# Weights as one stream of contiguous blocks, single steps for both x tiles in front, half banks for transposed x, and new orders

## What was changed

The weights lie in DRAM as one array in the order in which they are loaded, each block contiguous, with one row of it for each partition (before: columns of one wide matrix, or two rows of a matrix for each partition). The steps of the layer norm become single instructions and those of both tiles alternate; the centring of both tiles moves from VectorE to ScalarE, and the transposed x goes to halves of four banks, with a semaphore for each half. The high part of tile 0's x moves to VectorE. The `warm` steps between the transposes are gone (15 in front stay). The `up` products go by halves of the contraction. And all orders are new; the one output tile is stored as 384 and 128 columns instead of 256 and 256.

```diff
-OUT_PARTS = [(0, 0, 512), (1, 0, 256), (1, 256, 512)]
+OUT_PARTS = [(0, 0, 512), (1, 0, 384), (1, 384, 512)]
 LOADS = [
-    ('x', 0), ('x', 1), ('w', 0, 0), ('w', 0, 1), ('w', 1), ('d', 0), ('w', 2), ('w', 3),
...
-    ('bit', 1, 3), ('d', 3), ('d', 4), ('bit', 2, 0), ('d', 5), ('d', 6), ('d', 8), ('d', 7),
-    ('bit', 2, 1), ('bit', 2, 3), ('bit', 2, 2), ('d', 9), ('bit', 2, 4),
+    ('x', 0), ('x', 1), ('w', 0, 0), ('w', 0, 1), ('w', 2), ('w', 1), ('d', 0), ('bit', 0, 1),
...
+    ('d', 3), ('bit', 1, 3), ('w', 10), ('bit', 2, 0), ('bit', 2, 1), ('d', 6), ('bit', 2, 4), ('d', 5),
+    ('bit', 2, 2), ('bit', 2, 3), ('d', 9), ('d', 8), ('d', 7),
 ]
 PE_ORDER = [
-    ('xt', 0), ('warm', 4), ('xt', 1), ('warm', 2), ('up', 0), ('xqt', 0), ('up', 1), ('up', 2),
...
-    ('down', 7), ('down', 8), ('bp', 0), ('bp', 1), ('down', 9), ('bp', 2), ('down', 10), ('bp', 3),
-    ('bp', 4), ('down', 11), ('down', 12), ('down', 13), ('bp', 5), ('down', 14), ('down', 15), ('bd', 0),
+    ('xt', 0, 0), ('xt', 0, 1), ('xt', 1, 0), ('xt', 1, 1), ('up', 0), ('up', 1), ('xqt', 0), ('up', 2),
...
+    ('down', 7), ('bp', 0), ('down', 8), ('bp', 1), ('down', 9), ('bp', 2), ('down', 10), ('bp', 3),
+    ('down', 11), ('bp', 4), ('down', 12), ('bp', 5), ('down', 13), ('down', 14), ('down', 15), ('bd', 0),
     ('down', 16), ('q8t', 1, 0), ('q8t', 1, 1), ('bd', 1), ('bd', 2),
 ]
 ACT_ORDER = [
...
-    ('bit_sum', 1, 3), ('d_hi', 3), ('h_hi', 3), ('d_hi', 4), ('h_hi', 4), ('silu', 9), ('round', 1, 0), ('round', 1, 1),
-    ('d_hi', 5), ('bit_sum', 2, 0), ('d_hi', 6), ('h_hi', 5), ('d_hi', 7), ('relu', 0), ('sq', 0), ('relu', 1),
-    ('sq', 1), ('bit_sum', 2, 1), ('relu', 2), ('sq', 2), ('bit_sum', 2, 2), ('d_hi', 8), ('bit_sum', 2, 3), ('bit_sum', 2, 4),
-    ('relu', 3), ('sq', 3), ('relu', 4), ('round', 2, 0), ('sq', 4), ('round', 2, 1), ('relu', 5), ('d_hi', 9),
-    ('sq', 5), ('q8cp', 1, 0),
+    ('d_hi', 5), ('silu', 8), ('bit_sum', 2, 1), ('bit_sum', 2, 2), ('bit_sum', 2, 3), ('bit_sum', 2, 4), ('silu', 9), ('d_hi', 6),
+    ('relu', 0), ('sq', 0), ('h_hi', 4), ('round', 2, 0), ('relu', 1), ('sq', 1), ('d_hi', 7), ('round', 2, 1),
+    ('relu', 2), ('sq', 2), ('d_hi', 8), ('relu', 3), ('sq', 3), ('relu', 4), ('sq', 4), ('h_hi', 5),
+    ('d_hi', 9), ('relu', 5), ('sq', 5), ('q8cp', 1, 0),
 ]
 DVE_ORDER = [
...
-    ('d_lo', 8), ('h_lo', 5), ('q8', 0), ('bit_means', 2), ('b_prod', 3), ('q8c', 0), ('round', 2, 2), ('b_max', 3),
-    ('clip', 2, 0), ('round', 2, 3), ('b_prod', 4), ('clip', 2, 1), ('b_max', 4), ('clip', 2, 2), ('round', 2, 4), ('clip', 2, 3),
-    ('b_prod', 5), ('clip', 2, 4), ('b_max', 5), ('d_lo', 9), ('b_scale', 1), ('q8', 1), ('out_scale', 0), ('q8c', 1),
+    ('bn', 0), ('aggr', 0), ('vq', 0), ('bn', 1), ('r0', 0), ('aggr', 1), ('sd', 0), ('rs', 0),
+    ('vq', 1), ('dg', 0), ('r0', 1), ('sd', 1), ('rs', 1), ('dg', 1), ('x_hi', 0, 0), ('w_lo', 0, 0),
+    ('x_hi', 0, 1), ('x_lo', 1, 0), ('x_lo', 0, 0), ('x_lo', 0, 1), ('x_lo', 1, 1), ('w_lo', 0, 1), ('w_lo', 1), ('w_lo', 2),
...
+    ('f_prod', 8), ('f_prod', 9), ('bit_means', 2), ('d_lo', 6), ('b_prod', 0), ('round', 2, 2), ('h_lo', 4), ('clip', 2, 0),
+    ('b_max', 0), ('b_prod', 1), ('round', 2, 3), ('b_max', 1), ('d_lo', 7), ('clip', 2, 1), ('b_prod', 2), ('b_max', 2),
+    ('round', 2, 4), ('d_lo', 8), ('b_scale', 0), ('clip', 2, 2), ('q8', 0), ('clip', 2, 3), ('q8c', 0), ('b_prod', 3),
+    ('clip', 2, 4), ('b_max', 3), ('b_prod', 4), ('b_prod', 5), ('b_max', 4), ('out_scale', 0), ('b_max', 5), ('h_lo', 5),
+    ('d_lo', 9), ('b_scale', 1), ('q8', 1), ('q8c', 1), ('add_float', 0), ('add_bit', 0), ('q8cp', 1, 1), ('add_float', 1),
 ]
...
-                sp.dma_start(raw_pair(p), w_all[:, lo:lo + P_COLS[p]]).then_inc(got_w[p], 16)
+                sp.dma_start(raw_pair(p), block("w", p)).then_inc(got_w[p], 16)
...
+            def centred(t):
+                act.wait_ge(mean_ready, t + 1)
+                nc.scalar.activation(xc[:, t, :], xin[:, t, :], ACT.Identity, bias=mv[:, t, 0:1], scale=-1.0).then_inc(xc_ready[t], 1)
...
+            def x_transposes(t, h):
+                pe.wait_ge(xc_ready[t], 1)
+                pe.wait_ge(diag_ready[t], 1)
+                for k in range(2):
+                    lo = P * (2 * h + k)
+                    ins = nc.tensor.matmul(XT_BANKS[t][h][:, P * k:P * (k + 1)], xc[:, t, lo:lo + P], dg[:, t, :],
                                            start=True, stop=True)
```

More of the change, by code:

```diff
@@ L62 @@
-    ('sq', 5), ('q8cp', 1, 0),
+    ('root', 0), ('xc', 0), ('x_abs', 0), ('root', 1), ('w_hi', 0, 0), ('xc', 1), ('idb',), ('w_hi', 0, 1),
+    ('x_hi', 1, 0), ('x_hi', 1, 1), ('w_hi', 1), ('x_abs', 1), ('w_hi', 2), ('tables',), ('d_hi', 0), ('w_hi', 3),
+    ('silu', 0), ('bit_sum', 0, 0), ('bit_sum', 0, 1), ('h_hi', 0), ('w_hi', 4), ('t_hi', 0), ('t_hi', 1), ('w_hi', 5),
+    ('d_hi', 1), ('silu', 1), ('xqT_copy', 0), ('silu', 2), ('xqT_copy', 1), ('bit_sum', 0, 2), ('w_hi', 6), ('t_hi', 2),
@@ new lines @@
+    ('silu', 3), ('d_hi', 2), ('bit_sum', 0, 3), ('t_hi', 3), ('bit_sum', 1, 0), ('w_hi', 7), ('bit_sum', 1, 1), ('silu', 4),
+    ('h_hi', 1), ('bit_sum', 1, 2), ('w_hi', 8), ('silu', 5), ('w_hi', 9), ('d_hi', 3), ('bit_sum', 1, 3), ('w_hi', 10),
+    ('silu', 6), ('d_hi', 4), ('round', 1, 0), ('silu', 7), ('round', 1, 1), ('h_hi', 2), ('bit_sum', 2, 0), ('h_hi', 3),
+    ('d_hi', 5), ('silu', 8), ('bit_sum', 2, 1), ('bit_sum', 2, 2), ('bit_sum', 2, 3), ('bit_sum', 2, 4), ('silu', 9), ('d_hi', 6),
@@ L67 @@
[L67 to L71, removed]
@@ L85, in spans, with block_shape, bass_kernel @@
     return [(o, min(step, n - o)) for o in range(0, n, step)]
-def bass_kernel(nc, x, w_all, w_down, w_bg, w_bu, w_bd, consts, out):
+KC = HID // P
+F_TILES = spans(FFN, P)
+NF = len(F_TILES)
+FP = list(range(NF))
+FP.insert(S_AT, "s")
+I_CHUNKS = spans(BIT, P)
+NI = len(I_CHUNKS)
+NM = SERIES + 1
+D_ROWS = [P] * NM + [n for _, n in F_TILES]
+P_ROWS = [P if j == "s" else F_TILES[j][1] for j in FP]
+P_COLS = [2 * KC * n for n in P_ROWS]
+def block_shape(what, n, k=0):
+    if what == "w":
+        return P, P_COLS[n] if n else P_COLS[0] // 2
+    if what == "d":
+        return D_ROWS[DG[n][0]], HID * DG[n][1]
+    if n == DOWN:
+        c0, c1 = DOWN_CHUNKS[k]
+        return I_CHUNKS[c0][1], HID * (c1 - c0)
+    return P, BIT
+BLOCKS = [b for b in LOADS if b[0] != "x"]
+BLOCK_AT = {}
+STREAM = 0
+for _b in BLOCKS:
+    BLOCK_AT[_b] = STREAM
+    STREAM += block_shape(*_b)[0] * block_shape(*_b)[1]
+def bass_kernel(nc, x, stream, consts, out):
     TOK, H = x.shape
[L90 to L93, removed]
+    G = SERIES
+    I = BIT
     TT = TOK // P
[L95 to L99, removed]
     I_PAD = NI * P
@@ L102, in bass_kernel @@
     NC = len(B_COLS)
-    NM = G + 1
     ND = NM + NF
-    assert TT == 2 and H == 512 and consts.shape[0] == P and TOK <= 256 and G == 6 and NC == 3
-    FP = list(range(NF))
-    FP.insert(S_AT, "s")
+    assert TT == 2 and H == HID and consts.shape[0] == P and stream.shape[0] == STREAM and NC == 3
     NP = len(FP)
     PAIR_OF = {j: p for p, j in enumerate(FP)}
-    P_ROWS = [P if j == "s" else F_TILES[j][1] for j in FP]
-    P_COLS = [2 * KC * n for n in P_ROWS]
-    D_ROWS = [P] * NM + [n for _, n in F_TILES]
     GROUP_OF = {u: g for g, (o, c) in enumerate(DG) for u in range(o, o + c)}
@@ L207, in bass_kernel @@
         acc = bank[0:TT]
+        XT_BANKS = [(bank[0], bank[6]), (bank[1], bank[7])]
         F_RING = 4
@@ L222, in bass_kernel @@
         pad_zero = sem("pad_zero")
-        stats_v = sem("stats_v")
+        stats_done = sem("stats_done")
+        mean_ready = sem("mean_ready")
+        var_ready = sem("var_ready")
         root_ready = sem("root_ready")
-        rstd_v = sem("rstd_v")
-        diag_ready = sem("diag_ready")
-        xc_ready = sem("xc_ready")
+        root_inv = sem("root_inv")
+        std_ready = sem("std_ready")
+        rstd_ready = sem("rstd_ready")
+        diag_ready = [sem(f"diag_ready{t}") for t in range(TT)]
+        xc_ready = [sem(f"xc_ready{t}") for t in range(TT)]
         xabs_ready = sem("xabs_ready")
         quant_v = sem("quant_v")
-        x_tp = sem("x_transposed")
-        xhi_ready = sem("xhi_ready")
-        xlo_ready = sem("xlo_ready")
+        x_tp = [[sem(f"x_transposed{t}_{h}") for h in range(2)] for t in range(TT)]
+        xhi_ready = [[sem(f"xhi_ready{t}_{h}") for h in range(2)] for t in range(TT)]
+        xlo_ready = [[sem(f"xlo_ready{t}_{h}") for h in range(2)] for t in range(TT)]
+        w0_hi = [sem("w0_hi_gate"), sem("w0_hi_up")]
         xq_tp = sem("xq_transposed")
@@ L346, in load_x, with block, load_w @@
                 sp.dma_start(xin[:, t, :], x_t[t, :, :]).then_inc(got_x[t], 16)
-            def load_w(p, side=0):
-                j = FP[p]
+            def block(*b):
+                rows, cols = block_shape(*b)
+                return stream[BLOCK_AT[b]:BLOCK_AT[b] + rows * cols].rearrange("(p c) -> p c", p=rows)
```

(72 more changed lines are left out.)

153 lines of the change are left out of this document (72 added, 81 removed), and 6 rows, old and new, of tables (LOADS, PE_ORDER).

## What the kernel has to compute

```python
def bitlinear(x, w, scale):
    w_mean = jnp.mean(jnp.abs(w))
    w_q = jnp.clip(jnp.round(w / (w_mean + EPS)), -1.0, 1.0)
    return jnp.einsum('...i,oi->...o', x, w_q * w_mean * scale)

def reference(x, ...):                      # x: (2, 1024, 512), H = 512
    xn = _layernorm(x)
    # branch 1: 128 hidden units, a series of 6 terms
    approx_up, gate_pre = xn @ up_w.T, xn @ gate_w.T
    delta = gate_pre - local_point
    out = approx_up @ local_approx_output.T
    for m in 1..6:
        dterm = exp(log|delta| * m - discount_factor[m-1])   # sign by odd m
        out += (dterm * approx_up [* (|delta| <= 2.5) if m > 4]) @ fuse_weight[:, :, m-1].T
    # branch 2: 1,248 hidden units
    out += (silu(xn @ ffn_gate_w.T) * (xn @ ffn_up_w.T)) @ ffn_down_w.T
    # branch 3: 1,376 hidden units, ternary weights, int4 and int8 activations
    xq = int4_quant(xn)                     # by the mean of |xn| of each row
    inter = int8_quant(bitlinear(xq, w_up, s_up) * relu(bitlinear(xq, w_gate, s_gate)) ** 2)
    return x + out + bitlinear(inter, w_down, s_down)
```

## Where the time went without the edit

| what | value |
|---|---|
| time, median of 3 runs | 95.39 us (95.13 to 95.54) |
| the profiled execution | 94.38 us, span 92.3 us on its slowest core (87.6 to 92.3) |
| busy, of the span | PE 89%, DVE 80%, ACT 68%, POOL 4% |
| DMA | 20.05 MB, 70% of 16 engines' span in the queue of the weights |
| moved in 0 to 50 us | 14.3 MB (windows of 8.4, 4.1, 4.5, 13 and 20 us at 174, 284, 316, 291 and 322 GB/s) |
| PE's waits, largest | 3.4 us for DVE's clip of the down weights, 1.8 us for the first diagonal |
| mean granted TensorE clock, slowest core | 0.918 |

### Its profile

The page is one execution under the profiler, slowest core; times in us unless marked ns, Lnnn a source line. Parts: engine busy times, 40 slices in busy tenths (PEclk is TensorE's granted clock), DMA queues, the critical chain, the costliest instruction groups (busy, mean ns, idle before and its releaser), DMA issues.

```text
span 92.3 us, 1424 instructions; the slowest of 8 cores (87.6 to 92.3 us)
## 1 busy us (share of the span) xinstructions
PE 81.9 (89%) x503; PEld 52.0 (56%) x503; DVE 73.9 (80%) x165; ACT 63.1 (68%) x100; POOL 4.1 (4%) x8
## 2 busy tenths in 40 slices
PE   3983989999999999999999999999999993199780
PEld 1323677888876886885856944445444540034560
DVE  2179979999869798899796989574979899996940
ACT  4119599533799989887997897929989999000300
POOL 0000007200000001000002000000000300000000
PEclk9999999998888889988888889999999999859999
DMA  1979999999999999999996898999810007000032
GB/s 16 250 193 273 277 309 301 310 222 266 293 374 309 314 322 325 331 368 333 337 292 188 229 396 252 266 302 365 240 49 0 0 20 137 0 7 0 9 122 97
DMA packets 8598, 20.05 MB, mean 217 GB/s; under 512 B 2128, under 2 KB 2512, under 8 KB 8592
## 3 DMA queue, kind: packets, MB, share of 16 engines
q1 hardware_dynamic: 8448, 19.89, 70.4%
q10 hardware_dynamic: 144, 0.07, 0.3%
HBM read 19.08 MB, written 0.52 MB: 212 GB/s over the span
## 4 chain that ended last, share of the span: by engine, by line
issue 27%; DMA 26%; DVE 21%; PE 12%; ACT 7%; SPq 3%; POOLq 1%; POOL 1%; ACTq 0%
DMA w_bit_raw_up<-in_w_bu 12%; DMA w_down_raw<-in_w_all 9%; PE bank L834 7%; DMA xin<-in_x 5%; DVE up_rings L583 4%; ACT w_bit L459 3%; PE bank L746 2%; DVE w_bit_down L615 2%; DVE w_bit_down L609 2%; DVE up_rings L663 2%; PE bank L793 1%; DVE w_down_split L588 1%; DVE prod_max_of_chunk L670 1%; ACT w_down_split L451 1%; PE bank L841 1%
## 5 line engine op out<-in xcount | busy, mean ns | idle before, releaser
L777 PE MATMUL bank<-xT_split,up_rings 128*128 128x256 f16 (+1 forms) x264 | 33.9, 293 | 0.3 <-ACT xT_split L416 0.2
L777 PEld LDWEIGHTS bank<-xT_split,up_rings 128*128 128x128 f16 (+1 forms) x264 | 27.9, 108 | 6.2 <-issue 0.8
L445 ACT ACTIVATE up_rings<-up_rings 128x1024 f16<-128x1024 f32 (+2 forms) x12 | 11.6, 963 | 4.5 <-DMA up_rings<-in_w_all 3.2
L588 DVE SCALAR_TENSOR_TENSOR w_down_split<-w_down_raw,w_down_split 128x1024 f16<-128x1024 f32 (+2 forms) x10 | 10.6, 1058 | 4.7 <-ACT w_down_split L451 4.7
L793 PE MATMUL bank<-w_down_split,h_split 128*128 128x512 f16 (+1 forms) x60 | 13.9, 379 | 0.0
L583 DVE SCALAR_TENSOR_TENSOR up_rings<-up_rings 128x1024 f16<-128x1024 f32 (+2 forms) x12 | 13.0, 1107 | 0.2 <-ACT up_rings L445 0.2
L451 ACT ACTIVATE w_down_split<-w_down_raw 128x1024 f16<-128x1024 f32 (+2 forms) x10 | 9.2, 921 | 3.6 <-DMA w_down_raw<-in_w_down 2.4
L793 PE MATMUL bank<-w_down_split,term_split 128*128 128x512 f16 x42 | 11.5, 427 | 0.0
L834 PE MATMUL bank<-w_bit_down,up_rings 128*128 128x256 bf16 (+3 forms) x33 | 6.6, 364 | 4.1 <-DVE w_bit_down L615 3.4
L812 PE MATMUL bank<-w_bit,xqT 128*128 128x512 bf16 (+1 forms) x48 | 9.9, 357 | 0.0
L793 PEld LDWEIGHTS bank<-w_down_split,h_split 128*128 128x128 f16 (+1 forms) x60 | 5.9, 98 | 6.8
(11 more groups left out here) (85 smaller groups left out, 96.2 us busy)
## 6 DMA issues: line engine op xcount, KB each, us to landing
up_rings<-in_w_all SPq DMA_DIRECT2D x9, 512.0 KB, 8.1
w_bit_raw_gate_down<-in_w_bg SPq DMA_DIRECT2D x4, 688.0 KB, 9.1
w_bit_raw_up<-in_w_bu SPq DMA_DIRECT2D x4, 688.0 KB, 11.7
w_down_raw<-in_w_down SPq DMA_DIRECT2D x4, 512.0 KB, 8.5
w_down_raw<-in_w_all SPq DMA_DIRECT2D x3, 512.0 KB, 8.6
w_bit_raw_gate_down<-in_w_bd SPq DMA_DIRECT2D x2, 768.0 KB, 8.6
w_bit_raw_gate_down<-in_w_bd SPq DMA_DIRECT2D x2, 512.0 KB, 12.2
xin<-in_x SPq DMA_DIRECT2D x2, 256.0 KB, 4.1
```

What stands on the lines that cost most here:

```text
L445: nc.scalar.mul(split_pair(p, 0)[:, cols], raw_pair(p)[:, cols], WS).then_inc(w_hi, 1)
L588: nc.vector.scalar_tensor_tensor(split_group(g, 1), raw_group(g), WS, split_group(g, 0), ALU.mult, ALU.subtract).then_inc(d_lo, 1)
L777: ins = nc.tensor.matmul(to, up_weights(p, wp, side, k), xT[:, xp, k, :], start=(k == 0 and wp == xp), stop=(k == KC - 1 and xp == 1))
```

## A guess before measuring

The prediction took TensorE to bound the kernel; 1.0 us at the front, 3.4 us of wait and 1.5 us of slow products made 5.9 us, or 89.5 us. Giving back about 1 us, it predicted 90.5 us, range 88.0 to 94.3 us.

## Timing with the edit

The edit cost 2.6% of the run time.

The changed kernel takes 98.0 us (median of 4 runs, 96.94 to 100.22), the kernel before 95.26 us beside it: a ratio of 1.0261, with a 95% interval of 1.0191 to 1.033. It is slower, by 1.9 to 3.3%. The profiled execution took 96.94 us, and its slowest core spans 95.1 us; the eight cores lie between 93.1 and 95.1 us, where before they lay between 87.6 and 92.3 us.

What follows compares the result with a forecast made beforehand.

Steps and rivals of the forecast that it cites:

- TensorE bounds the kernel: From the first up products to 72 us TensorE was said to be busy without a gap, at a granted clock of 0.85 to 0.96.
- 3.4 us of wait and 1.5 us of slow products at the end: Before and in the last down products: summing and rounding down weights earlier was to remove both amounts.
- the term of 1.5 us: Last down products: they take 4.06 us where as many columns take 2.58 us later; 1.5 us was to go.
- that of 3.4 us: Before the last down products: TensorE's wait of 3.42 us for the last clip was to go, counted as 3.4 us.
- the stretch where the prediction saw room: Stretches with VectorE busy 17.54 of 22.00 us, over which the rounding of the down weights was to be spread.
- 1.0 us would come off the front: Before the up products: removing four products of zeros (1.03 us) and alternating the norm's steps was to save 1.0 us.
- ScalarE's early sums would give back about 1 us: Before the last silu: down-weight sums wait for blocks landing near 59 us, while TensorE wants the silu's bank near 58 us.
- The side named as the strongest way to a slower kernel: Middle: last silu or held-back d blocks stall TensorE over 6 us as the clock falls, about 96.5 us; slower had 0.08.
- TensorE hides the loads: Away from the last down-weight blocks, TensorE's work was said to cover the loads; no size was given.
- What the layout gives: Weight loads: contiguous blocks may move faster, helping just where the last down-weight blocks land; no size was given.

## Looking back

### Why the prediction was wrong

The prediction was 90.5 us, with a range of 88.0 to 94.3 us and 0.87 on faster; the changed kernel takes 98.0 us against 95.26 us.

**The main cause.** The new orders of loads and engines let ScalarE's first relu of branch 3, the step that VectorE's last long stretch of work waits for, start at 67.61 instead of 63.31 us, 4.3 us later (on the median of the eight cores at 66.3 instead of 61.0 us). Behind that relu VectorE needs 19.3 us to the last rounding to int8, as it needed 19.4 us before; over all cores of the nine kernels that were profiled this interval is 19.0 to 20.7 us. The start is held up from two sides, and either is enough. With the old middle and only the end of the change, the sums of absolute values over the down weights, which wait for their loads, stand ahead of the relu on ScalarE; it starts at 68.59 us, and the kernel takes 97.97 us where the one before takes 95.11 us. With the new middle and the old end it starts at 67.76 us, and the kernel takes 99.23 us beside 94.96 us. Layout and front with all old orders behind them take 95.12 us beside 94.17 us. So the two delays do not add up: the relu needs ScalarE free and its inputs made, and waits for the later one. In the changed kernel the two come close together: on six cores ScalarE was the later, and on two the relu waited for TensorE's product (0.29 and 1.23 us).

**That TensorE bounds the kernel, so that its waits come off the time: this is the step that failed.** It was read from 60 us without a gap. In the last 29 us of the kernel before, VectorE bounds it: it is busy for 17.95 of the 19.40 us behind the relu, while TensorE is busy for 15.98 us and then waits 3.42 us for it. The prediction even named VectorE's 7.99 busy us of 8.40, but took them for the cost of late rounding and not for the saturated part of a chain of 19.4 us that goes on whether TensorE waits or not. In the changed kernel TensorE fills up as well (19.30 of 19.30 us), since it starts its branch 3 products at 63.30 instead of 58.44 us, and both reach the end within 0.33 us of each other. So in the changed kernel the late relu and the late products are each enough for the late end.

**That 3.4 us of wait and 1.5 us of slow products at the end would go: both are gone, but only the slow products were worth time.** The down products of branch 3 run without that wait and take 2.54 instead of 4.06 us, and the total over the down weights comes at 66.59 instead of 72.06 us. The span ends 8.2 instead of 9.6 us behind the last rounding, 1.4 and not 4.9 us. In the kernel before, one core waited 2.16 us with products of 2.55 us behind it and ended 8.3 us behind its last rounding, and another waited 2.15 us with products of 3.96 us and ended 9.7 us behind. With the new layout and front under the old orders a core waited 3.00 us, with fast products, and ended after 8.2 us. So the term of 1.5 us was about right, and that of 3.4 us was worth nothing. VectorE's rounding did not move either into the stretch where the prediction saw room: the first of it runs at 69.59 us, behind the relu.

**That 1.0 us would come off the front: lost on the way.** The up products start 1.4 us earlier (11.97 to 10.60 us). But up block 2 is loaded ahead of block 1, whose high part ScalarE can start only at 13.98 us; TensorE waits 1.5 us for it, and resumes at 15.09 us. With block 1 ahead again the wait moved to the first down product (4.1 us). With the old orders behind it the front brought up products at 10.34 us, and yet the first relu at 63.19 us, with a time level with the kernel before.

**That ScalarE's early sums would give back about 1 us: the delay on ScalarE was seen, but not what it holds up.** The forecast was that the last silu would wait for the down weights to land, with about 1 us lost on TensorE. In the changed kernel ScalarE starts the sums that are left at 62.25 us, since it stood 2.26 us for a float down block, and is through them at 66.4 us; the silu comes only then, and TensorE never waits for its product on the profiled core. What it holds up besides is the first relu, which starts the closing chain, and that is 4.3 us late.

**The side named as the strongest way to a slower kernel is what happened in part.** It put 96.5 us on a stall of over 6 us in the middle, by the last silu or by float down blocks held back behind the down weights, with a falling clock, and 0.08 on slower. TensorE does wait 3.15 us for such a block, and the granted clock was 0.84 from 57.0 to 67.6 us. The rest of its 10.9 us of gaps lies where the prediction had put nothing, with the words that TensorE hides the loads: it waits for up blocks, among them 2.47 us for up block 7, which was issued at 22.11 us and landed 16.82 us later. Such blocks queue behind the branch 3 blocks that the new order issues first. This is the load of block 7 in the chain of work that ended last in the changed kernel:

```profile
22.11 16.82 DMA up_rings<-in_stream
```

The Trainium skill says in DMA: Bandwidth & Descriptors, under Queues, rings and completion order, that each DMA engine takes descriptors in the order of its ring. By that rule a block that is issued behind others starts behind them, and the trace agrees: the median block of up weights (512 KB) lands 10.9 us after its issue, and 8.1 us before the change, at nearly the same rate (329 and 322 GB/s from 30 to 50 us).

Those waits cost less than their sum, as the granted clock of the profiled core is 1.00 instead of 0.85 from 17 to 50 us: 27.5 busy us are 27.5 us at full clock, and the 33.0 us before were 28.1. Where they were closed, the clock fell back: with up blocks 1, 7 and 8 in order TensorE had no gap from 30 to 50 us, at 0.85, and the kernel still took 95.84 us against 94.17 us.

**What the layout gives.** It was expected to matter little, and does not show more: alone it has a ratio of 0.9856 (interval 0.9757 to 0.9955), which rests on two runs, while the medians of all runs are 93.82 and 94.17 us. What the front costs or gives beside it is not settled, and neither is how much of the middle's delay belongs to single blocks: with block 1 in order the relu starts 2.7 us earlier, but the ratio to the kernel before is 1.0258, as with the change whole (1.0261), and with block 4 early the waits went to blocks 5, 7 and 8.

### What to carry to other kernels

When one engine waits near the end, look first for the engine that works without a pause there and ask what starts its stretch. A later start of that stretch is paid in full, and a wait beside it cost nothing here. Then look at the waiting engine again: if it starts its own last stretch later, it fills up too, and both have to be moved. In a fixed list, a step that waits for a load must not stand ahead of the step that starts the closing chain, however useful it is to have it early. A load order is judged by when each block is first needed: putting blocks with slack ahead of it moves all later ones, and mending a single one moved the wait on. Reading all cores of one execution is a cheap experiment: two cores with the same wait, and slow products on only one of them, told what each was worth.
